# A routed feed-forward stage: routing weights spread by DMA instead of a matmul, their product on another engine, and a down projection in fp32

## The edit

The routing weights of a chunk, transposed to one row per expert, stay in fp32 and are stored to a buffer in device memory. For each pair two DMAs read one row each and write it onto 64 partitions, into a ring of four buffers. VectorE makes gate times up into a ring of four; GpSimd multiplies it with the spread weights, both from on-chip SBUF memory, into a third ring. The selection matmul and its masks, ScalarE's high part and GpSimd's low part are gone. The down projection takes fp32 operands, four 128x128 products a pair, and its weights are loaded as they are. The bank that the spread used goes to the gate and up products, which now alternate between two pairs of banks. The core of the diff:

```diff
-        wdn = sb("wdn", [P, 2, NP * P], F16)
+        wdn = sb("wdn", [P, NP * P], F32)
...
-        b_cT = sb("b_cT", [P, 2, CT], F16)
+        b_cT = sb("b_cT", [E32, CT], F32)
         b_silu = sb("b_silu", [P, 2, CT], F32)
-        b_su = sb("b_su", [P, 2, CT], F32)
-        b_act = sb("b_act", [P, 2, CT], F32)
-        b_ah = sb("b_ah", [P, LAG + 1, CT], F16)
-        b_al = sb("b_al", [P, LAG + 1, CT], F16)
+        b_su = sb("b_su", [P, RING, CT], F32)
+        b_act = sb("b_act", [P, RING, CT], F32)
...
+        comb_rows = nc.dram_tensor("comb_rows", (2, E32, CT), F32).ap()
+        b_sp = stage[:, 0, :].rearrange("p (n t) -> p n t", n=RING)
...
-        GU, SPREAD = (ps4[:, 2, :], ps4[:, 0, :], ps4[:, 3, :]), ps4[:, 1, :]
+        GU = ps4[:, 2:4, :], ps4[:, 0:2, :]
...
+                if k == WDN_TILE:
+                    sp.dma_start(wdn[:, 0:PAIRS * P], w_down_d).then_inc(wdn_loaded, 16)
+                    sp.dma_start(wdn[:, PAIRS * P:NP * P], sh_down_d).then_inc(wdn_loaded, 16)
...
+            def store_comb(c):
+                sp.wait_ge(b_cT_ready, c + 1)
+                sp.dma_start(comb_rows[c % 2, :, :], b_cT[:, :]).then_inc(comb_stored, 16)
+                sp.wait_ge(comb_stored, 16 * (c + 1))
+
+            def load_spread(c, e):
+
+                q = PAIRS * c + e
+                at_least(sp, b_act_ready, q + 1 - RING)
+                for half in range(2):
+                    row = comb_rows[c % 2, 2 * e + half, :].partition_broadcast(SEQ)
+                    sp.dma_start(b_sp[half * SEQ:(half + 1) * SEQ, q % RING, :], row)\
+                      .then_inc(b_sp_loaded[q % RING], 16)
...
+            store_comb(0)
+            for i in range(NC + 3):
+                B, E = i, i - 3
+                for e in range(PAIRS):
+                    if has(B):
+                        load_spread(B, e)
+                    if e == S["ctx_lo"] + 4 and 1 <= i < NC:
+                        load_ctx("C", i)
+                    if e == S["d_update"] + 4 and has(E):
+                        store(E)
+                if has(B + 1):
+                    store_comb(B + 1)
...
-            step(pool.memset(sel[:, :, :, :], 0.0))
-            step(pool.affine_select(out=sel[:, :, :, :], in_=sel[:, :, :, :], compare_op=ALU.not_equal,
-                                    fill=1.0 / WSCALE, base=0, pattern=[[-2, PAIRS], [-1, 2], [0, SEQ]],
-                                    channel_multiplier=1))
-            pool.affine_select(out=sel[:, :, :, :], in_=sel[:, :, :, :], compare_op=ALU.not_equal,
-                               fill=1.0 / WSCALE, base=-E32, pattern=[[-2, PAIRS], [-1, 2], [0, SEQ]],
-                               channel_multiplier=1).then_inc(const_ready, 1)
-
...
-            def low_part(c, e):
-
-                n = NP * c + e
-                pool.wait_ge(b_ah_ready, n + 1)
-                at_least(pool, b_down_done, n - LAG)
-                pool.tensor_tensor(b_al[:, n % (LAG + 1), :], b_act[:, n % 2, :], b_ah[:, n % (LAG + 1), :],
-                                   ALU.subtract).then_inc(b_al_ready, 1)
+            def weigh_pair(c, e):
+
+                n, q = NP * c + e, PAIRS * c + e
+                pool.wait_ge(b_u_used, n + 1)
+                pool.wait_ge(b_sp_loaded[q % RING], 2 * 16 * (q // RING + 1))
+                at_least(pool, b_down_done, n + 1 - RING)
+                pool.tensor_tensor(b_act[:, n % RING, :], b_su[:, q % RING, :], b_sp[:, q % RING, :], ALU.mult)\
+                    .then_inc(b_act_ready, 1)
...
-            def comb_hi(c):
+            def comb_copy(c):
                 act.wait_ge(b_combT_ready, c + 1)
-                at_least(act, b_spread_ready, PAIRS * (c - 1))
-                at_least(act, b_cl_ready, c - 1)
-                act.activation(b_cT[0:E32, c % 2, :], m("comb_T")[0:E32, :], ACT.Copy, scale=ROUTED_SCALE)\
-                   .then_inc(b_ch_ready, 1)
+                at_least(act, comb_stored, 16 * c)
+                act.activation(b_cT[:, :], m("comb_T")[0:E32, :], ACT.Copy, scale=ROUTED_SCALE / WSCALE)\
+                   .then_inc(b_cT_ready, 1)
...
-            def act_hi(c, e):
-                n = NP * c + e
-                act.wait_ge(b_act_ready, n + 1)
-                at_least(act, b_down_done, n - LAG)
-                act.activation(b_ah[:, n % (LAG + 1), :], b_act[:, n % 2, :], ACT.Copy).then_inc(b_ah_ready, 1)
...
-            def comb_lo(c):
-                dve.wait_ge(b_ch_ready, c + 1)
-                at_least(dve, b_spread_ready, PAIRS * (c - 1))
-                STT(out=b_cT[E32:2 * E32, c % 2, :], in0=m("comb_T")[0:E32, :], scalar=ROUTED_SCALE,
-                    in1=b_cT[0:E32, c % 2, :], op0=ALU.mult, op1=ALU.subtract).then_inc(b_cl_ready, 1)
-
             def pair(c, e):
 
-                n = NP * c + e
+                n, q = NP * c + e, PAIRS * c + e
                 dve.wait_ge(b_silu_ready, n + 1)
                 dve.wait_ge(b_up_ready, n + 1)
                 if e < PAIRS:
-                    TT(b_su[:, n % 2, :], u_bank(n), b_silu[:, n % 2, :], ALU.mult).then_inc(b_u_used, 1)
-                    dve.wait_ge(b_u_used, n + 1)
-                    dve.wait_ge(b_spread_ready, PAIRS * c + e + 1)
-                    at_least(dve, b_al_ready, n - 1)
-                    TT(b_act[:, n % 2, :], SPREAD, b_su[:, n % 2, :], ALU.mult).then_inc(b_act_ready, 1)
+                    at_least(dve, b_act_ready, q + 1 - RING)
+                    TT(b_su[:, q % RING, :], u_bank(n), b_silu[:, n % 2, :], ALU.mult).then_inc(b_u_used, 1)
                 else:
-                    at_least(dve, b_al_ready, n - 1)
-                    STT(out=b_act[:, n % 2, :], in0=u_bank(n), scalar=1.0 / WSCALE, in1=b_silu[:, n % 2, :],
-                        op0=ALU.mult, op1=ALU.mult).then_inc(b_act_ready, 1)
-                    dve.wait_ge(b_act_ready, n + 1)
+                    at_least(dve, b_down_done, n + 1 - RING)
+                    STT(out=b_act[:, n % RING, :], in0=u_bank(n), scalar=1.0 / WSCALE, in1=b_silu[:, n % 2, :],
+                        op0=ALU.mult, op1=ALU.mult).then_inc(b_shared_ready, 1)
+                    dve.wait_ge(b_shared_ready, c + 1)
                     dve.engine_nop().then_inc(b_u_used, 1)
 
             def b_update(c):
                 dve.wait_ge(b_down_done, NP * (c + 1))
                 STT(out=xchunk(c), in0=ps_out[:, :].rearrange("p (j d) -> p j d", d=P),
-                    scalar=tgs[:, GF0:GF0 + 1], in1=xchunk(c), op0=ALU.mult, op1=ALU.add).then_inc(b_x_done, 1)
+                    scalar=tg[:, GF0:GF0 + 1], in1=xchunk(c), op0=ALU.mult, op1=ALU.add).then_inc(b_x_done, 1)
...
             def gate_up(c, e):
+
                 n = NP * c + e
                 x = (nB.hi[:, c % 2, :], nB.lo[:, c % 2, :])
                 if e == 0:
                     pe.wait_ge(nB.hi_ready, c + 1)
                     pe.wait_ge(nB.lo_ready, c + 1)
                     at_least(pe, b_u_used, n)
-                    if c >= 2:
-                        pe.wait_ge(c_pT_copied, BP * (c - 2) + 2)
-                else:
-                    at_least(pe, b_u_used, n - 1)
+                if e < 2 and c >= 2:
+                    pe.wait_ge(c_pT_copied, BP * (c - 2) + 2 + e)
+                if e >= 2:
+                    pe.wait_ge(b_silu_ready, n - 1)
                 split_mm(g_bank(n), wpart(wgu_g, e), x).then_inc(b_g_ready, 1)
-                at_least(pe, b_silu_ready, n)
-                if e == 0 and c >= 2:
-                    pe.wait_ge(c_pT_copied, BP * (c - 2) + 3)
+                if e >= 2:
+                    pe.wait_ge(b_u_used, n - 1)
                 split_mm(u_bank(n), wpart(wgu_u, e), x).then_inc(b_up_ready, 1)
-
-            def spread(c, e):
-
-                if e == 0:
-                    pe.wait_ge(b_cl_ready, c + 1)
-                at_least(pe, b_act_ready, NP * c + e)
-                w = sel[:, e, :, :].rearrange("p a b -> p (a b)")
-                pe.matmul(SPREAD, w, b_cT[:, c % 2, :], start=True, stop=True).then_inc(b_spread_ready, 1)
 
             def down(c, e):
                 n = NP * c + e
                 if e == 0:
                     at_least(pe, b_x_done, c)
                     at_least(pe, c_on_ready, BP * (c - 1))
-                pe.wait_ge(b_ah_ready, n + 1)
-                pe.wait_ge(b_al_ready, n + 1)
+                if e < PAIRS:
+                    pe.wait_ge(b_act_ready, PAIRS * c + e + 1)
+                else:
+                    pe.wait_ge(b_shared_ready, c + 1)
                 for j in range(JT):
                     t = slice(j * P, (j + 1) * P)
-                    last = split_mm(ps_out[:, t], (b_ah[:, n % (LAG + 1), t], b_al[:, n % (LAG + 1), t]),
-                                    wpart(wdn, e), start=(e == 0 and j == 0), stop=(e == NP - 1), shared=True)
+                    last = pe.matmul(ps_out[:, t], b_act[:, n % RING, t], wdn[:, e * P:(e + 1) * P],
```

(83 more changed lines are left out.)

## The computation

```python
scores = jax.nn.sigmoid(logits)                 # 32 per token
...                                             # the best 4 of 8 groups, then the best 8
tkw = tkw / (tkw.sum(-1, keepdims=True) + 1e-20)
tkw = tkw * SCALE
combine = (jax.nn.one_hot(tki, E, dtype=tkw.dtype) * tkw[..., None]).sum(1)
g = jax.nn.silu(jnp.einsum('th,eih->tei', h, w_gate))
u = jnp.einsum('th,eih->tei', h, w_up)
routed = jnp.einsum('tei,ehi->th', g * u * combine[:, :, None], w_down)
sg = jax.nn.silu(h @ sh_gate.T)
shared = sg * (h @ sh_up.T) @ sh_down.T
return (routed + shared).reshape(B, S, Hd)
```

## Baseline

| | |
|---|---|
| time, median of 3 runs | 859.25 us (858.66 to 860.49) |
| profiled execution | 861.11 us |
| its span in the trace | 859.4 us |
| TensorE busy | 666.9 us, 78% |
| VectorE busy | 606.2 us, 71% |
| ScalarE busy | 504.6 us, 59% |
| GpSimd busy | 456.6 us, 53% |
| mean granted TensorE clock | 0.917 of full speed |
| DMA | 35.34 MB moved, mean 41 GB/s |

### Its profile

One profiled execution on the slowest core, in us unless ns is written; L12 is line 12 of the kernel. 1 busy time (PEld: TensorE's weight loads), 2 busy tenths in 40 slices (PEclk: granted clock), 3 DMA queues, 4 the chain that ended last, 5 costly groups with the idle time before them and its releaser, 6 DMA issues.

```text
span 859.4 us, 20637 instructions
## 1 busy us (share of the span) xinstructions
PE 666.9 (78%) x7452; PEld 464.0 (54%) x7452; DVE 606.2 (71%) x1362; ACT 504.6 (59%) x913; POOL 456.6 (53%) x445
## 2 busy tenths in 40 slices
PE   6047988996079696897899689789789978998663
PEld 6045777775036354564566366466456645666352
DVE  4994887865167678779769778867976876775540
ACT  2645775663246383674686487387468647565533
POOL 6538875750648385277269339519726723633122
PEclk9999999999569999999899899899989989997675
DMA  9522562362100000000001001000000000000000
GB/s 305 178 60 60 158 179 73 79 73 57 31 19 17 10 14 22 5 14 23 5 2 41 12 1 29 20 5 27 22 5 2 26 1 2 25 3 5 10 13 13
DMA packets 32098, 35.34 MB, mean 41 GB/s; under 512 B 5152, under 2 KB 26144, under 8 KB 31232
## 3 DMA queue, kind: packets, MB, share of 16 engines
q1 hardware_dynamic: 27456, 24.71, 9.4%
q0 software_dynamic: 4544, 9.32, 4.9%
HBM read 24.70 MB, written 9.31 MB: 40 GB/s over the span
## 4 chain that ended last, share of the span: by engine, by line
PE 44%; DVE 27%; issue 9%; POOL 8%; ACT 7%; DMA 3%; SPq 0%; DVEq 0%; ACTq 0%; POOLq 0%
PE ps L1528 7%; PE ps L1529 6%; PE ps L1530 6%; DVE b_act L1378 3%; PE ps L1751 3%; DVE b_su L1374 3%; POOL b_al L636 3%; PE ps L1758 2%; PE ps L1684 2%; POOL stage L685 2%; DVE stage L1237 2%; PE ps_out L1528 2%; ACT w L912 2%; PE ps_misc L1778 2%; PE ps_out L1529 2%
## 5 line engine op out<-in xcount | busy, mean ns | idle before, releaser
L636 POOL TENSOR_TENSOR b_al<-b_act,b_ah 128x512 f16<-128x512 f32 x136 | 157.5, 1161 | 116.1 <-ACT b_ah L891 115.4
L884 ACT ACTIVATE b_silu<-ps 128x512 f32<-128x512 f32 x136 | 80.5, 592 | 68.2 <-PE ps L1530 67.4
L663 POOL DMA_INDIRECT a_rows<-x_rows,slot_token x78 | 94.0, 1205 | 46.7 <-issue 17.6
L1374 DVE TENSOR_TENSOR b_su<-ps,b_silu 128x512 f32<-128x512 f32 x128 | 88.0, 688 | 41.5 <-ACT b_silu L884 25.5
L891 ACT ACTIVATE b_ah<-b_act 128x512 f16<-128x512 f32 x136 | 85.1, 625 | 34.6 <-DVE b_act L1378 32.5
L1528 PE MATMUL ps_out<-wdn,b_ah 128*128 128x128 f16 x544 | 101.9, 224 | 2.8 <-POOL b_al L636 2.3
L1378 DVE TENSOR_TENSOR b_act<-ps,b_su 128x512 f32<-128x512 f32 x128 | 88.5, 692 | 19.0 <-POOL b_al L636 11.6
L1529 PE MATMUL ps_out<-wdn,b_ah 128*128 128x128 f16 x544 | 101.7, 224 | 0.0
L1530 PE MATMUL ps_out<-wdn,b_al 128*128 128x128 f16 x544 | 101.5, 223 | 0.0
L1684 PE MATMUL ps<-b_cT,sel 128*128 128x512 f16 x128 | 50.7, 396 | 53.6 <-DVE b_act L1378 52.1
L685 POOL DMA_INDIRECT stage<-y_slots,idx_u x64 | 61.6, 963 | 35.5 <-DMA y_slots<-a_y 23.5
(11 more groups left out here) (309 smaller groups left out, 2029.0 us busy)
## 6 DMA issues: line engine op xcount, KB each, us to landing
y_slots<-a_y SPq DMA_DIRECT2D x39, 128.0 KB, 1.9
stage<-a_w SPq DMA_DIRECT2D x2, 1024.0 KB, 11.2
x_rows<-a_rows SPq DMA_DIRECT2D x8, 256.0 KB, 2.3
cxC_f<-ctxT SPq DMA_DIRECT2D x8, 256.0 KB, 3.0
out<-a_r SPq DMA_DIRECT2D x8, 256.0 KB, 2.4
a_rows<-x_rows,slot_token POOLq DMA_INDIRECT x78
a_r<-ctxT SPq DMA_DIRECT2D x1, 1024.0 KB, 5.4
cbuf<-ctxT SPq DMA_DIRECT2D x1, 1024.0 KB, 9.7
```

What stands on the lines that cost most here:

```text
L636: pool.tensor_tensor(b_al[:, n % (LAG + 1), :], b_act[:, n % 2, :], b_ah[:, n % (LAG + 1), :], ALU.subtract).then_inc(b_al_ready, 1)
L663: pool.indirect_dma_start(a_rows[:, k % 4, h, :], None, x_rows, at)\
L884: act.activation(b_silu[:, n % 2, :], g_bank(n), ACT.Silu, scale=1.0 / WSCALE)\
L1374: TT(b_su[:, n % 2, :], u_bank(n), b_silu[:, n % 2, :], ALU.mult).then_inc(b_u_used, 1)
```

## Timing with the edit

The edit saved 1.1% of the run time.

The kernel after takes 850.26 us (median of 4 runs, 849.74 to 851.18) against 859.69 us before, a ratio of 0.9892 with a 95% interval of 0.9875 to 0.9909. It is faster by 9.4 us; 820 us had been forecast, outside whose range (790 to 845) the time lies.

A forecast was written before the change was run, and what follows sets the result against it. TensorE was taken to bound steady chunks while pairs run undisturbed, VectorE while it also routes the next chunk. 859 - 29 (seven full chunks) - 8 (first chunk, setup, weight splits) = 822, likeliest 820 us, range 790 to 845.

The forecast's parts named there:

- TensorE's waits for GpSimd's product itself: Strongest slower case: GpSimd's product 1.4 us, down products wait, 0.2 us more in 136 pairs, about 880 us; slower 0.10.
- six of the sixteen second products per chunk stand on VectorE's stretches: 6 x 0.7 = 4.2 us: Routing, chunk's start, last stage's layer norm: removing VectorE's second products there saves 4.2 us a chunk, 29 over seven.
- TensorE's own work unchanged: Per pair, TensorE loses a 0.22 us spread and 0.66 us of f16 down products, gains 0.88 us of fp32 ones.
- The spread's DMAs in time: Routing-weight spread for each pair: its DMAs run up to four pairs ahead, some 8 us, and should land in time.
- GpSimd's product "of the same size, below the pair period": In each pair GpSimd swaps its 1.16 us subtraction for a same-size product and should stay below the pair period.
- First chunk and setup, 8 us: First chunk, shorter constant setup and two weight splits fewer in the expert stage give some 8 us more.
- A TensorE that pauses less keeps its clock better: Claimed beside the first-chunk and setup gain: with fewer pauses TensorE keeps its clock better; no separate size given.

## Looking back

### Why the forecast was wrong

**Main cause.** The change moved a 128x512 fp32 product of every pair from VectorE to GpSimd, and while GpSimd makes it, VectorE's short instructions with both operands in SBUF stand still, and so do the SBUF copy of the routing and the key masks: a maximum of 64 elements took 1.74 us beside the product and 0.23 us with GpSimd free. That happens where VectorE routes the next chunk and TensorE waits for it. In a steady chunk (the middle chunks 3 to 5) VectorE's held time, what its instructions take beyond the undisturbed time of their like, rose from 4.6 to 8.2 us. That gave back what the removed products had saved: TensorE's pauses stayed at 9.4 us a chunk (9.8 before), and a chunk took 71.6 us (71.7 before). With the product made over 64 of its 512 columns alone (the others left out) the held time was 0.7 us, TensorE's pauses 4.5, a steady chunk took 64.9, and the kernel 807.67 us; with it narrow only in pairs 10 to 15, around the routing, 812.61 us. (The narrow product also takes away the holds that the kernel before had.) With the whole product put back on VectorE the kernel took 826.41 us, 24 us less than with it on GpSimd, though VectorE does 88 us more work. TensorE's waits for GpSimd's product itself are no rival to this: 0.1 us a steady chunk.

**The step that failed** is "six of the sixteen second products per chunk stand on VectorE's stretches: 6 x 0.7 = 4.2 us" a chunk, 29 us over seven. The products did go, but the sum took all other instructions of that stretch at their old times, and these grew by 3.6 us a chunk. The forecast looked at GpSimd's product only for its own length against the time of a pair. In chunk 6, where GpSimd gathers no rows and its queue is gone before the routing (from pair 12 on a product begins 0.1 us behind its operand), that maximum took 0.23 us, the time from the end of the router's tanh to the routing weights fell from 9.2 to 8.3 us, and the chunk won 4.1 us, about the size forecast. In the steady ones that time rose from 10.9 to 11.6 and they won 0.1 to 0.2 us each.

The Trainium skill, page "SBUF — State Buffer", section "Who interferes with whom", states that a VectorE instruction with two SBUF inputs contends with a GpSimd instruction that reads SBUF, that a copy or a tensor_scalar can when it runs in a two-port mode, and that with at most one SBUF input outside those modes it does not. The trace agrees: the two-input maxima took 1.74 and 1.80 us, a copy 0.84, a key mask 1.93 beside the product, while a subtraction with one operand in PSUM took 0.68. A gather by GpSimd did not hold a two-input addition (0.29 us).

**TensorE's own work unchanged: right.** The four fp32 down products of a pair take 0.89 us, forecast as 0.88, against 0.66 for twelve fp16 ones plus 0.22 for the spread.

**The spread's DMAs in time: right but for the first chunk.** With three quarters of the spread's DMAs left out, all but those of a chunk's first four pairs, the kernel took 849.41 us. In the trace of the kernel after, only two products waited for a spread, 9.8 us in all and both at the start of the first chunk, where TensorE then stood 1.92 us before its first down products.

**GpSimd's product "of the same size, below the pair period": half right.** It takes 1.29 us instead of the 1.16 of the subtraction; with a gather and its issue it makes 2.42 us, over the 2.19 us that TensorE needs for an undisturbed pair. So GpSimd carries a queue into the routing stretch. With only the early products of a chunk (pairs 0 to 9) made over 64 columns that queue was shorter (the product of pair 10 began 2.5 us behind its operand instead of 5.6) and the kernel took 829.29 us.

**First chunk and setup, 8 us: half.** The first chunk's end came 4.0 us earlier, of which the expert stage and its two weight splits account for 0.3.

**"A TensorE that pauses less keeps its clock better": did not come.** In a steady chunk TensorE paused no less, and the granted clock is 0.95 of full speed before and after; with the narrow product in all pairs, where its pauses were halved, it was 0.97. At the end of the program, where no pairs run, it turned the other way. Busy time and clock of 20 us in the last attention there, taken from the same place: before, after, and with the products of pairs 0 to 9 narrow (columns: PE, PEld, DVE, ACT, POOL; clock, DMA share, GB/s).

```profile
802.40:822.40 20.00, 15.66 (x200) 9.78 (x200) 10.93 (x13) 12.52 (x14) 0.17 (x1) 0.76 0.00 1
```

```profile
786.00:806.00 20.00, 16.37 (x189) 10.43 (x190) 11.45 (x13) 10.55 (x12) 0.00 (x0) 0.59 0.01 2
```

```profile
768.90:788.90 20.00, 13.90 (x195) 8.04 (x193) 11.91 (x15) 12.77 (x15) 0.00 (x0) 0.79 0.01 2
```

The work is nearly the same in all three (189 to 200 products of TensorE). The first ran at a mean clock of 0.76, the second at 0.59, and the same batch of attention products took 1.04 us in the one and 1.83 us in the other. What follows the last chunk's update took 85.4 us before, 89.4 after and 84.8 with those early products narrow. So 4.0 of the 15.5 us won up to there were lost again. In the other runs it took 85.8 (key masks on ScalarE) or 89.4 to 90.4 us (the other four). Why the clock came back later was not tried.

**What is left open.** How the 6.7 us by which the narrow product in all pairs shortens a steady chunk divide between the holds themselves (4.4 us from the tanh to the routing weights) and what follows from them (TensorE's waits for the last key mask, the clock after a pause) was read from traces, not tried. TensorE's pauses make up 4.9 us of the 6.7; its busy time fell as well, from 62.2 to 60.4 us, at a clock of 0.97 instead of 0.95. That the masks' holds count only in part is shown: with the key masks on ScalarE, which took 5.8 us off VectorE in a steady chunk, that chunk fell by 1.8 us and the kernel took 836.87 us.

### What to carry to other kernels

Before an elementwise product goes to GpSimd, look at what VectorE does beside it: short instructions whose operands all lie in SBUF grew from 0.2 to 1.8 us each here, so price the product by the number of them that it can hit, above all where another engine waits for their outcome. A product of two SBUF operands cost 0.69 us on VectorE here and 1.29 us on GpSimd, and the slower place also slowed the other engine. When an engine is relieved, check in the trace after that its remaining instructions kept their old durations before looking for a new wait.

### What was not expected of the hardware

- The hold lasts to the end of GpSimd's instruction: a maximum of 0.2 us ended within 0.1 us of the end of a 1.28 us product, and in the kernel before of a 1.18 us subtraction (1.61 us for the same maximum). An instruction that was under way first was not held: a key mask that began 0.24 us ahead of a product took its 0.48 us, and the product 1.36 us instead of 1.28.
- A VectorE product of two SBUF operands takes the same 0.69 us as one with an operand in PSUM when nothing holds it, and up to 1.45 us when something does.
- At the end of the program the same attention work at a granted clock of 0.59 instead of 0.76 went with 4 us of difference between kernels that differ only ahead of it.
